# Edge-free tiles of a graph network's third layer: turned by transposes in the DMA instead of by matmuls on TensorE

### What does this kernel compute?

```python
h = relu(layernorm(x))
x = x + gat(relu(gat(h, W1, att_src1, att_dst1, b1)), W2, att_src2, att_dst2, b2)
h = relu(layernorm(x))
x = x + gcn(relu(gcn(h, W1, b1)), W2, b2)      # W1, W2, b1, b2 of the convolution

def gcn(x, W, b):
    h = x @ W
    dinv = rsqrt(degree)
    return segment_sum(h[src] * (dinv[src] * dinv[dst])[:, None], dst) + b
def gat(x, W, att_src, att_dst, b):
    h = x @ W
    e = leaky_relu((h @ att_src)[src] + (h @ att_dst)[dst], 0.2)
    return segment_sum(softmax_by_dst(e)[:, None] * h[src], dst) + b
```

### What was edited?

The chain's tiles count as crossed: ScalarE writes a high fp16 half from the rows, VectorE subtracts it for the low half, and two transposes in the DMA put them into `z3_hi` and `z3_lo`, whose layout gets the tile as its outer dimension. Two more half buffers are taken from `atts_bc` and `attd_bc`. The first stripe of a batch waits for all six transposes of it.

```diff
-        self.crossed = layer == 1 and g >= FIRST_CROSSED or layer == 2 and g >= SECOND_CROSSED
+        self.chain = batch is not None
+        self.crossed = self.chain or layer == 1 and g >= FIRST_CROSSED or layer == 2 and g >= SECOND_CROSSED
+        self.half_at = self.turn_at if self.chain and part == 0 else self.turn_at - 1
...
+            if not t.chain:
+                t.half_slot, t.cross_slot = t.xn % 3, t.xn % KEEP
+            else:
+                t.half_slot = 3 + (next_of("chained") - 1) % 2
+                t.cross_slot = KEEP + t.half_slot - 3
+            t.half_ago = half_users.get(t.half_slot)
...
-        z_half = [b[:, 0:D].bitcast(F16) for b in res]
+        z_half = [b[:, 0:D].bitcast(F16) for b in (*res, atts_bc, attd_bc)]
...
             def cross_half(t):
-                s = t.xn % KEEP
+                s = t.cross_slot
                 sp.wait_ge(half_ready, t.xn + 1)
-                if t.xn >= KEEP:
-                    sp.wait_ge(h_ready, t.g - KEEP + 1)
-                sp.dma_start_transpose(z_cross[s][:, 0:KC, :], z_half[t.xn % 3][:, 0:D]).then_inc(half_crossed[s], 16)
+                if t.chain:
+                    wait(sp, stripe_ready, t.batch * KC)
+                    to = z3_hi[:, t.part]
+                else:
+                    if t.xn >= KEEP:
+                        sp.wait_ge(h_ready, t.g - KEEP + 1)
+                    to = z_cross[s][:, 0:KC, :]
+                sp.dma_start_transpose(to, z_half[t.half_slot][:, 0:D]).then_inc(half_crossed[s], 16)
...
+                to = z3_lo[:, t.part] if t.chain else z_cross[s][:, KC:2 * KC, :]
+                sp.dma_start_transpose(to, z_half[t.half_slot][:, D:2 * D]).then_inc(rest_crossed[s], 16)
...
                 for t in due(w):
                     if t.crossed:
+                        if t.half_at == w:
+                            cross_half(t)
                         cross_rest(t)
                 for t in due(w + 1):
-                    if t.crossed:
+                    if t.crossed and t.half_at == w:
                         cross_half(t)
...
             def stripe(t, side_step):
-                pe.wait_ge(z3_lo_ready, (t.batch + 1) * THREE)
+                if t.part == 0:
+                    for p in batch_rows[t.batch]:
+                        pe.wait_ge(half_crossed[p.cross_slot], p.cross_count * 16)
+                        pe.wait_ge(rest_crossed[p.cross_slot], p.cross_count * 16)
...
-                            last = nc.tensor.matmul(ps_h[t.slot][:, a, 0:HALF], wp[:, c, m * P:(m + 1) * P], zp[:, c, :],
+                            last = nc.tensor.matmul(ps_h[t.slot][:, a, 0:HALF], wp[:, c, m * P:(m + 1) * P], zp[:, :, c, :],
...
             def window(w):
                 gat = gat_of(w)
+                for t in due(w):
+                    if t.chain:
+                        low_rows(t)
                 t = tile(w, -1)
...
                 for t in due(w):
-                    if t.crossed:
+                    if t.crossed and not t.chain:
                         low_rows(t)
```

More of the change, by code:

```diff
@@ L58, in __init__ @@
         self.g, self.layer, self.pos, self.mixed, self.batch, self.part = g, layer, pos, mixed, batch, part
-        self.crossed = layer == 1 and g >= FIRST_CROSSED or layer == 2 and g >= SECOND_CROSSED
+        self.chain = batch is not None
+        self.crossed = self.chain or layer == 1 and g >= FIRST_CROSSED or layer == 2 and g >= SECOND_CROSSED
         self.turn_at = turn_at if turn_at is not None else g - 2 if self.crossed else g - 1
-        self.chain = batch is not None
+        self.half_at = self.turn_at if self.chain and part == 0 else self.turn_at - 1
         self.of = None
@@ L69 @@
 THREE = 3
+KEEP = 6
 def order_of_tiles(NT, PURE, FREE, batches):
@@ L129, in number_tiles @@
     n = dict.fromkeys(("pn", "ln", "top", "k", "li", "x", "c", "r", "hn", "hr", "an"), 0)
-    per = {}
+    per, half_users = {}, {}
     def next_of(*key):
@@ L150, in number_tiles @@
             t.xn = next_of("crossed") - 1
+            if not t.chain:
[4 more added lines that the diff above has]
+            t.half_ago = half_users.get(t.half_slot)
+            half_users[t.half_slot] = t
+            t.cross_count = next_of("cross", t.cross_slot)
         else:
@@ L229, in build @@
     assert PURE % THREE == 0
-    KEEP = 6
     GATS = (1, 2)
@@ L307, in build @@
         z = [sb(f"z{s}", [P, D]) for s in range(2)]
-        z3_lo = sb("z3_lo", [P, KC, THREE * P], F16)
+        z3_lo = sb("z3_lo", [P, THREE, KC, P], F16)
         b3_turned = sb("b3_turned", [P, 2, KC])
@@ L404, in build @@
         z4_f = [row_iota[:, (5 + 3 * k) * P:(8 + 3 * k) * P] for k in range(2)]
-        z3_hi = row_iota[:, 11 * P:11 * P + KC * THREE * P // 2].bitcast(F16).rearrange("p (c q) -> p c q", c=KC)
+        z3_hi = row_iota[:, 11 * P:11 * P + KC * THREE * P // 2].bitcast(F16).rearrange("p (r c q) -> p r c q", r=THREE, c=KC)
         e_diag, e_arg, e_wt, e_wt_t = (row_iota[:, (k + 1) * P:(k + 2) * P] for k in range(4))
@@ L438, in build @@
         rest_ready = sem("rest_ready")
-        half_crossed = [sem(f"half_crossed{s}") for s in range(KEEP)]
-        rest_crossed = [sem(f"rest_crossed{s}") for s in range(KEEP)]
+        half_crossed = [sem(f"half_crossed{s}") for s in range(KEEP + 2)]
+        rest_crossed = [sem(f"rest_crossed{s}") for s in range(KEEP + 2)]
         x_ready = [sem(f"x_ready{s}") for s in range(2)]
@@ L460, in build @@
         chain_ready = sem("chain_ready")
-        z3_hi_ready = sem("z3_hi_ready")
-        z3_lo_ready = sem("z3_lo_ready")
         stripe_ready = sem("stripe_ready")
@@ L584, in cross_half @@
             def cross_half(t):
-                s = t.xn % KEEP
+                s = t.cross_slot
                 sp.wait_ge(half_ready, t.xn + 1)
-                if t.xn >= KEEP:
-                    sp.wait_ge(h_ready, t.g - KEEP + 1)
-                sp.dma_start_transpose(z_cross[s][:, 0:KC, :], z_half[t.xn % 3][:, 0:D]).then_inc(half_crossed[s], 16)
+                if t.chain:
[6 more added lines that the diff above has]
+                sp.dma_start_transpose(to, z_half[t.half_slot][:, 0:D]).then_inc(half_crossed[s], 16)
             def cross_rest(t):
-                s = t.xn % KEEP
+                s = t.cross_slot
                 sp.wait_ge(rest_ready, t.xn + 1)
-                sp.dma_start_transpose(z_cross[s][:, KC:2 * KC, :], z_half[t.xn % 3][:, D:2 * D]).then_inc(rest_crossed[s], 16)
+                to = z3_lo[:, t.part] if t.chain else z_cross[s][:, KC:2 * KC, :]
+                sp.dma_start_transpose(to, z_half[t.half_slot][:, D:2 * D]).then_inc(rest_crossed[s], 16)
             def load(t):
@@ L636, in window @@
                 for t in due(w + 3):
-                    if not t.by_pool and not t.crossed:
+                    if not t.by_pool and (t.chain or not t.crossed):
                         (load_x if t.layer == 1 else load)(t)
@@ L935, in upper_parts @@
                 act.wait_ge(z_turned, t.tn + 1)
[L936 to L945, removed]
+                ago = next((p for p in reversed(Q[:t.pn]) if not p.crossed and p.hn == t.hn - 2), None)
+                if ago is not None:
+                    act.wait_ge(h_ready, ago.hr + 1)
+                nc.scalar.activation(pair3(z_hi[t.hn % 2]), psum_pair(ps_z), ACT.Copy).then_inc(z_hi_ready, 1)
             def evict_stripe(t):
@@ L973, in make_half @@
             def make_half(t):
[L974 to L978, removed]
+                if ago := t.half_ago:
+                    act.wait_ge(half_crossed[ago.cross_slot], ago.cross_count * 16)
+                elif t.chain:
+                    act.wait_ge(dots_done, 3 * ET)
+                if t.layer in (1, 3):
+                    nc.scalar.activation(z_half[t.half_slot][:, 0:D], input_of(t)[:, :], ACT.Relu, bias=nmr[t.s8][:, 0:1],
                                          scale=rstd[t.s8][:, 0:1]).then_inc(half_ready, 1)
                 else:
-                    nc.scalar.activation(z_half[t.xn % 3][:, 0:D], input_of(t)[:, :], ACT.Relu,
+                    nc.scalar.activation(z_half[t.half_slot][:, 0:D], input_of(t)[:, :], ACT.Relu,
                                          scale=shrink[t.s8][:, 0:1]).then_inc(half_ready, 1)
@@ L1061, in _ @@
             turned_tiles = [t for t in Q if not t.crossed]
+            batch_rows = [[t for t in Q if t.chain and t.batch == b] for b in range(sum(BATCHES))]
             def turn(t):
@@ L1065, in turn @@
                 if t.tn > 0:
[L1066 to L1070, removed]
+                    pe.wait_ge(z_lo_ready, turned_tiles[t.tn - 1].hn + 1)
                 for c in range(KC):
@@ L1089, in products @@
                 s = t.slot
-                if t.crossed:
-                    k = t.xn % KEEP
-                    pe.wait_ge(half_crossed[k], (t.xn // KEEP + 1) * 16)
-                    pe.wait_ge(rest_crossed[k], (t.xn // KEEP + 1) * 16)
+                if t.chain:
```

(17 more changed lines are left out.)

### What did one profiled run look like?

One profiled execution on the slowest core, in us unless ns is written; L12 is line 12 of the kernel. 1 busy time (PEld: TensorE's weight loads), 2 busy tenths in 40 slices (PEclk: granted clock), 3 DMA queues, 4 the chain that ended last, 5 costly groups with the idle time before them and its releaser, 6 DMA issues.

```text
span 2149.8 us, 34993 instructions
## 1 busy us (share of the span) xinstructions
PE 2100.4 (98%) x12917; PEld 1309.9 (61%) x12917; DVE 1439.5 (67%) x3249; ACT 951.4 (44%) x1328; POOL 848.7 (39%) x1067
## 2 busy tenths in 40 slices
PE   8999999899999999999999999999999999999997
PEld 4666665556666666666566666666666666656664
DVE  8989754334676679777877577566566557866652
ACT  4444454443544545443454555343344443334442
POOL 3221168614333321254543343453244422336552
PEclk9999999999999999999999999999999999999998
DMA  5998999995656549988787554476698636776562
GB/s 186 234 224 202 216 232 194 178 224 163 199 179 204 201 160 226 238 210 210 259 294 241 190 170 141 136 261 236 226 336 324 220 115 221 234 233 212 198 192 93
DMA packets 297487, 452.13 MB, mean 210 GB/s; under 512 B 193267, under 2 KB 193465, under 8 KB 297190
## 3 DMA queue, kind: packets, MB, share of 16 engines
q1 hardware_dynamic: 256950, 277.21, 46.7%
q0 software_dynamic: 40368, 172.69, 25.5%
HBM read 235.03 MB, written 179.98 MB: 193 GB/s over the span
## 4 chain that ended last, share of the span: by engine, by line
PE 89%; DVE 4%; DMA 2%; issue 2%; ACT 1%; POOL 1%; SPq 0%; POOLq 0%; DVEq 0%; ACTq 0%
PE ps_h L1109 68%; PE ps_h L1128 11%; PE ps_z L1072 4%; PE ps_e L1207 1%; PE ps_e L1208 1%; PE ps_e L1197 1%; PE ps_e L1198 1%; DMA row_in_wide<-rows,pos_agg 1%; DMA row_x<-in_x,perm_x 1%; DVE bn L1296 1%; DMA edge_mem<-meta_rows 0%; DVE z_lo L1358 0%; DMA w_raw<-in_L_gnn_W 0%; DVE pre L1318 0%; ACT z L966 0%
## 5 line engine op out<-in xcount | busy, mean ns | idle before, releaser
L1109 PE MATMUL ps_h<-w_hi,x_keep 128*128 128x384 f16 x2568 | 529.2, 327 | 7.1 <-issue 7.0
L1109 PE MATMUL ps_h<-w_hi,z_hi 128*128 128x384 f16 x1572 | 386.3, 328 | 1.6 <-DVE w_lo L1286 1.6
L1109 PE MATMUL ps_h<-w_lo,z_hi 128*128 128x384 f16 x1572 | 386.7, 328 | 0.0
L1109 PE MATMUL ps_h<-w_hi,z_lo 128*128 128x384 f16 x1572 | 386.5, 328 | 0.0
L1109 PEld LDWEIGHTS ps_h<-w_hi,x_keep 128*128 128x128 f16 x2568 | 249.7, 98 | 173.4 <-issue 11.8
L1109 PE MATMUL ps_h<-w_lo,x_keep 128*128 128x384 f16 x1284 | 314.9, 327 | 0.0
L932 ACT ACTIVATE row_wide<-ps_h,grow 128x768 f32<-128x768 f32 x159 | 143.0, 899 | 365.8 <-PE ps_h L1109 365.0
L1362 DVE TENSOR_TENSOR z_lo<-ps_z,z_hi 128x768 f16<-128x768 f32 x131 | 125.0, 954 | 153.2 <-ACT z_hi L945 152.6
L757 POOL TENSOR_SCALAR veps<-mv 128x1 f32<-128x1 f32 x158 | 44.2, 280 | 441.9 <-DVE mv L1299 439.5
L1109 PEld LDWEIGHTS ps_h<-w_hi,z_lo 128*128 128x128 f16 x1572 | 154.2, 98 | 103.1 <-issue 2.0
L1109 PEld LDWEIGHTS ps_h<-w_lo,z_hi 128*128 128x128 f16 x1572 | 154.1, 98 | 102.9 <-issue 1.5
(11 more groups left out here) (262 smaller groups left out, 3628.6 us busy)
## 6 DMA issues: line engine op xcount, KB each, us to landing
rows<-row_wide SPq DMA_DIRECT2D x159, 384.0 KB
rows<-row_wide SPq DMA_DIRECT2D x40, 385.5 KB
row_in_wide<-in_x SPq DMA_DIRECT2D x40, 384.0 KB, 4.2
row_in_wide<-rows SPq DMA_DIRECT2D x40, 384.0 KB, 4.7
x_rows<-pre SPq DMA_DIRECT2D x40, 384.0 KB, 3.6
res<-x_rows SPq DMA_DIRECT2D x40, 384.0 KB, 4.4
pure_rows<-row_wide SPq DMA_DIRECT2D x39, 384.0 KB
row_in_wide<-pure_rows SPq DMA_DIRECT2D x39, 384.0 KB, 5.9
```

Of the source, the lines that this page charges most:

```text
L1109: last = nc.tensor.matmul(ps_h[s][:, a, 0:HALF], zp[:, c, :], wp[:, c, a * HALF:(a + 1) * HALF], start=(c == 0 and zp is zh and wp is hi), ...
```

### How fast was the old version?

| what | value |
|---|---|
| time, median of 3 runs | 2148.55 us (2145.15 to 2149.44) |
| span of the profiled execution | 2149.8 us |
| TensorE busy | 2100.4 us (98%) |
| VectorE, ScalarE, GpSimd busy | 1439.5, 951.4, 848.7 us |
| share of the chain that ended last: TensorE, VectorE, DMA | 89%, 4%, 2% |
| the same by line: L1109, L1128, L1072 (turns) | 68%, 11%, 4% |
| turns on TensorE, L1072 | 1020 transposes, 170 tiles |
| low half of a turned chain tile, L1358 | 39, median 950 ns |
| low half of a tile turned by the DMA, L1405 | 107, mean 954 ns |

### Faster or slower?

The edit cost 1.1% of the run time.

The changed kernel takes 2175.66 us (2158.4 to 2188.89, 11 runs) against 2148.55 us (2145.15 to 2156.66, 11 runs): 27.1 us more in the median. The ratio over all runs is 1.0108, 95% interval 1.0084 to 1.0133. It is about 1% slower, and its runs spread over 30 us where those of before spread over 12 us. The profiled execution spans 2180.3 us.

What follows compares the result with a forecast made beforehand. The prediction took TensorE to bound the kernel where the change acts: 2148.5 us less 25.7 us for 39 turns, plus 5 us for waits at first stripes, gave 2128 us, between 2121 and 2144 us.

Steps and rivals of the forecast that it cites:

- TensorE bounds these stages, and 39 turns of 0.66 us lie on the path: Stages holding the edge-free batches: TensorE's work lies back to back, so removing 39 turns of 0.66 us saves 25.7 us.
- The 78 transposes run where the transfers have room and land in 4.3 us at the median: Added transposes, in a stretch with room for transfers: they land in 4.3 us at the median, 12.1 us at the worst.
- Some batches wait a microsecond or two, 5 us in all: First stripe of some of 13 batches waits about a microsecond or two for the third tile's low half; 5 us allowed.
- The strongest way to the other side: Transfers queue behind gathers and loads, 8 us late in half of 13 batches: costs 52 us, time 2175 us; slower, chance 0.10.

### Why the prediction failed

- *TensorE bounds these stages, and 39 turns of 0.66 us lie on the path.* This held. A batch that waits for nothing is 1.98 us shorter, and with the transposes replaced by plain copies, which turn nothing, the kernel took 2120.96 us, 21.8 us less than the kernel before beside it (2142.79 us). The new layout of the stripes' operand costs nothing that shows there.
- *The 78 transposes run where the transfers have room and land in 4.3 us at the median.* This is the step that failed. The median was about right (4.6 us for the low halves whose landing the profile tells), but a batch waits for its latest transpose, and those landed up to 23.3 us after issue. The forecast took a landing time from the first two layers, and the room from a mean of the traffic; its sum did not price the transfers that run beside them, which only its rival named. In the fourth and last stage these are, above all, gathers of whole rows for the edge sums, several in a burst.
- *Some batches wait a microsecond or two, 5 us in all.* This is the term that was mis-sized: six batches waited, and that cost 47.6 us in the trace, 39.0 us of it TensorE's idle time and most of the rest slower matmuls behind five of the waits, where the granted clock was 0.50 (1.2 GHz) for some 3 us. Another 5.4 us went at a tile of the third stage.
- *The strongest way to the other side: transfers queue behind gathers and land 8 us late in half of the batches, 2175 us.* This is in kind what happened: six of 13 batches lost 47.6 us, though unequally (3.8 to 21.6 us each, not 8). That the time came out at 2175.66 us, within 1 us, is luck: another 5.4 us were lost elsewhere, and the runs spread over 30 us. This way had been given a chance of 0.10.

The main cause: transposes in the DMA and gathers of rows slow one another down, and the first stripe of a batch waits for the slowest transpose; six such waits cost the 47.6 us. Both halves are shown. With copies in place of the transposes, issued and waited for at the same places, no stripe waits and 21.8 us are gained (2120.96 against 2142.79 us). With the transposes kept and only the edge sums' gathers of the fourth and last stage cut to 8 numbers a row, five of the six waits are gone, and the change gains 10.8 us (2133.57 against 2144.41 us) where it lost 27 us. The copies rule out late issue as the main cause; it has a part in two of the six waits, where SyncE issued the low half 2 to 3 us after it was made. Whether it is the turning or the small packets of a transpose (768 of 256 B, a copy has 128 of 1536 B) is not separated.

With the gathers cut the change gains 10.8 us and not the 25.7 us of the turns. Where the rest went is read from traces, not isolated. About 4 us are lost at the first stripe of the last stage. And in all three kernels with transposes in the third stage, one tile beside the first batch loses 5 to 9 us, with a store of rows that lands late (15.4 and 17.7 us in two of them), and with copies that tile loses 0.5 us. TensorE's wait there, for a value of the attention sums from ScalarE, is 4.0, 7.1 and 8.9 us in the three, and 0.5 us at the longest with copies. Turning only the five batches of the third stage this way took 2138.81 us against 2142.79 us, 0.9980 of before.

How the two streams hold one another up inside the DMA engines is open. The packet records show only its size: undisturbed, a transpose's 256 B packets took 21 ns in the mean (1183 to 1190 us of the changed kernel); the 6 KB packets of GpSimd's queue, gathers most of them, took 293 ns (1940 to 2000 us of the kernel before). Between 1970 and 1975 us of the changed kernel, where both ran, they took 106 and 1717 ns in the mean; the medians of that stretch, 18 and 244 ns, are near those of before (18 and 234 ns), so a part of the packets was held up for long. The Trainium skill ("DMA: Bandwidth & Descriptors", section "Queues, rings and completion order") says that each DMA engine goes round between the queue rows that have work, one packet at a time. The trace agrees that neither stream is simply put behind the other: both lengthen.

### What carries over to other kernels?

A transfer that replaces work on a busy engine is priced by its slowest landing beside the traffic of its own stage, not by its median in another stage: look at what gathers run there, and in what bursts. Where several transposes end in one wait, the wait takes the maximum. To tell "issued too late" from "slowed on the way", replace the transfer by a plain copy at the same place.

### What did the runs show of the hardware?

- At its quickest, a transpose of 128 x 768 fp16 lands 2.5 us after its issue starts (2.8 us in the third stage and behind), of which the issue takes 1.2 us; beside bursts of gathers it took up to 23.3 us, and its issue up to 6.0 us.
- The gathers suffer too: between 1930 and 2000 us, those of base rows had a median of 11.1 us to landing instead of 5.1 us before the change.
- A wait of TensorE of some microseconds can cost more than itself: behind five of six, 24 matmuls took 5.3 to 5.7 us instead of 3.9 us, as the granted clock was 0.50 (1.2 GHz) for part of them; behind one wait of 3.6 us it stayed at 1.00.
- The loss varies from run to run: 2158 to 2189 us with the change, 2145 to 2157 us before.
